# Closing steps of the second attention, moved from a stage of their own into the attention and the experts

**Profile.** The page is one execution under the profiler, slowest core; times in us unless marked ns, Lnnn a source line. Parts: engine busy times, 40 slices in busy tenths (PEclk is TensorE's granted clock), DMA queues, the critical chain, the costliest instruction groups (busy, mean ns, idle before and its releaser), DMA issues. The chain is left out here.

```text
span 1552.5 us, 19150 instructions
## 1 busy us (share of the span) xinstructions
PE 1158.0 (75%) x6868; PEld 417.8 (27%) x6870; DVE 859.5 (55%) x1242; ACT 805.4 (52%) x1295; POOL 156.1 (10%) x216
## 2 busy tenths in 40 slices
PE   6885988882644823779999999994533698888987
PEld 4452222211543511222222222220332112122222
DVE  3545777742421136577898988810265355655555
ACT  3441777770110101246677777784001587888886
POOL 2100000001122140120111110001010200000000
PEclk9987999996656956598999999997767799999999
DMA  5753122104303414243332242001600780827350
GB/s 193 228 176 91 53 63 68 53 33 132 112 15 91 129 40 143 75 99 74 82 70 51 61 88 54 14 7 41 137 14 0 162 178 8 175 50 160 72 123 14
DMA packets 100598, 133.06 MB, mean 86 GB/s; under 512 B 24537, under 2 KB 81280, under 8 KB 96280
## 3 DMA queue, kind: packets, MB, share of 16 engines
q1 hardware_dynamic: 97240, 124.02, 31.3%
q0 software_dynamic: 3264, 7.83, 1.6%
HBM read 93.72 MB, written 40.51 MB: 86 GB/s over the span
## 5 line engine op out<-in xcount | busy, mean ns | idle before, releaser
L1398 ACT ACTIVATE t_prob<-t_s 128x512 f32<-128x512 f32 (+4 forms) x848 | 419.1, 566 | 172.1 <-PE t_s L1510 169.1
L1440 DVE TENSOR_REDUCE t_part_max<-t_m 128x2 f32<-128x1024 f32 (+3 forms) x448 | 438.9, 1031 | 122.1 <-PE t_m L1559 78.0
L1861 ACT ACTIVATE x_hm<-x_pu,x_b 128x1024 f32<-128x1024 f32 x256 | 271.7, 1113 | 51.4 <-PE x_pu L1906 51.4
L1528 PE MATMUL t_o<-t_prob,t_vo 128*32 128x512 f32 (+4 forms) x1696 | 213.6, 576 | 10.1 <-POOL t_prob L1385 5.4
L1906 PE MATMUL x_pu<-x_h,x_w 32*128 32x512 f32 x1024 | 148.8, 651 | 35.9 <-ACT x_hm L1861 31.1
L1510 PE MATMUL t_s<-q,k 98*128 98x512 bf16 (+8 forms) x592 | 168.4, 367 | 6.5 <-ACT t_prob L1398 6.1
L1883 DVE SCALAR_TENSOR_TENSOR x_we<-x_pe,x_b,x_wb 128x512 f32<-128x512 f32 x120 | 90.1, 751 | 127.3 <-PE x_pe L1917 127.3
L1917 PE MATMUL x_pe<-x_hm,x_w 128*32 128x512 f32 x1024 | 137.3, 608 | 1.2 <-ACT x_hm L1861 1.2
L1559 PE MATMUL t_m<-k,q 48*128 48x512 bf16 (+4 forms) x640 | 109.8, 360 | 36.8 <-PEq L101 18.0
L1889 DVE TENSOR_TENSOR x_acc<-x_acc,x_we 128x512 f32<-128x512 f32 x120 | 83.1, 692 | 4.1
L1510 PE MATMUL t_s<-q,fast_k 99*128 99x512 bf16 (+3 forms) x256 | 79.0, 394 | 3.4 <-ACT t_prob L1398 3.2
(11 more groups left out here) (197 smaller groups left out, 1074.4 us busy)
## 6 DMA issues: line engine op xcount, KB each, us to landing
x_wb<-w_t SPq DMA_DIRECT2D x128, 256.0 KB, 14.7
sums<-t_osb SPq DMA_DIRECT2D x32, 256.0 KB, 2.5
q<-q_first SPq DMA_DIRECT2D x64, 96.0 KB, 2.3
q<-q_other SPq DMA_DIRECT2D x64, 96.0 KB, 2.4
k_other<-a_parts SPq DMA_DIRECT2D x12, 384.0 KB, 4.3
e_num<-sums SPq DMA_DIRECT2D x16, 256.0 KB
e_inv<-inverses SPq DMA_DIRECT2D x16, 256.0 KB
f_w<-in_L_ffn_W SPq DMA_DIRECT2D x16, 256.0 KB, 3.5
```

The source lines that it names most:

```text
L1398: nc.scalar.activation(prob[w % path.pbufs][0:rows, h, c:], scores[r % RING][0:rows, c:], ACT.Exp, scale=DH ** -0.5).then_inc(s.ring_free, 1)
L1440: nc.vector.tensor_reduce(part_max[:, :, pair, t, part], mx[g % 2][:, :, 0:end - c], AXIS.X, ALU.max).then_inc(s.taken, 1)
L1528: last = nc.tensor.matmul(out[32 * head:32 * head + 32, c:], vo[path.turn[u] % 2][0:rows, kt, head, :], prob[w % path.pbufs][0:rows, h, c: ...
L1861: nc.scalar.activation(hm[n % HB][:], pu[n % RING][:], ACT.Gelu, bias=hw.b1[:, e:e + 1]).then_inc(active, 1)
```

**Timings so far.**

| what | us |
|---|---|
| median of 3 runs | 1551.69 |
| profiled execution, its own time | 1553.97 |
| its span in the trace | 1552.5 |
| TensorE matmul busy | 1158.0 (75%) |
| VectorE busy | 859.5 (55%) |
| ScalarE busy | 805.4 (52%) |
| GpSimd busy | 156.1 (10%) |

**Task.**

```python
x = x + L0_attention(layernorm(x), ctx, mask)
x = x + L0_top1_experts(layernorm(x))
x = x + L1_attention(layernorm(x), ctx, causal)      # out @ Wo.T + bo
# L1_ffn, on layernorm(x):
h = x @ Wm + bm
t = h.reshape(2048 * 8, 32)
w = softmax(t @ expert_emb)
topw, topi = top_k(w, 2)
hmid = gelu(einsum('td,edi->tei', t, W1) + b1)
eo = einsum('tei,eio->teo', hmid, W2) + b2
out = (take(eo, topi) * topw).sum(1).reshape(2048, 256) @ Wo + bo
```

**Patch.** For blocks 0 to 2 the closing steps run inside the second attention, at fixed places (`CLOSING`, counted in chunks of the next block's plan; a chunk is one head's scores of one key tile); for block 3 they run inside the experts, at fixed groups (`CLOSING_IN_EXPERTS`). They take one block at a time. In the attention TensorE writes their results to the two PSUM buffers of the row maxima, taken in turn with those; in the experts to the buffer of the last projection. The copies out of PSUM, on ScalarE before, are made by VectorE; the product with the inverse sums is made by GpSimd, by VectorE before; GpSimd issues the loads and stores of these steps. The experts' weights are loaded during the attention. To make room in SBUF, some buffers get shorter lives, the router's loops are unrolled and its normalized rows are written where a copy put them before, its zeros are a smaller tile that is broadcast, and the gather uses one `rest` buffer for two. The core of the diff:

```diff
+    m.v1 = sb("v1", [P, KT, D], FP32)
...
-        zero = sb("zero", [P, T // P * D], FP32)
-        xn = [sb(f"xn{b}", [P, TT, D], FP32) for b in range(2)]
+        zero = sb("zero", [P, D], FP32)
...
-            with pool.Fori(0, NB // 2) as p:
+            for p in range(NB // 2):
...
-                    nc.scalar.copy(rows[:, bass.ds((p * 2 + b) * TT, TT), :], xn[b][:]).then_inc(kept, 1)
...
+TAILS_IN_ATTENTION = 3
+CLOSING = {"fetch": 12, "invert": 20, "keep": 24, "load": 30, "divide": 42, "out": 52, "stats0": 54, "stats1": 55,
+           "mean": 56, "root": 56, "norm": 63, "turn": 66, "hidden": 71, "logits": 78, "exp": 82, "gates": 104,
+           "send": 107} | {f"gate{n}": 85 + n for n in range(16)}
+CLOSING_IN_EXPERTS = {"fetch": 0, "invert": 1, "keep": 1, "load": 2, "divide": 3, "out0": 6, "out1": 7, "stats0": 8,
+                      "stats1": 8, "mean": 8, "root": 8, "norm": 9, "turn0": 10, "turn1": 11, "hidden0": 12,
+                      "hidden1": 13, "logits": 14, "exp": 14, "gates": 31, "send": 31
+                      } | {f"gate{n}": 15 + n for n in range(16)}
+class Closing:
+    TURNS = {"out": (0, 1), "turn": (2, 3), "hidden": (4, 5), "logits": (6,), "gates": (7,)}
...
+    def gpsimd(t, pool, j, name):
+        nc, d = t.nc, t.d
+        rows = slice(j * H, (j + 1) * H)
+        if name == "fetch":
+            sums = d["sums"].rearrange("(n u r) (a c) -> u r n a c", u=2, r=DH, a=P // H)[1, 0, rows]
+            pool.dma_start(t.sums[:], sums).then_inc(t.sums_in, 16)
+        elif name == "keep":
+            pool.wait_ge(t.inverted, j + 1)
+            pool.dma_start(d["inverses"].rearrange("n (a c) -> n a c", a=P // H)[rows], t.sums[:]).then_inc(t.inv_out, 16)
+        elif name == "load":
+            pool.wait_ge(t.inv_out, 16 * (j + 1))
+            if j:
+                pool.wait_ge(t.made, 8 * (j - 1) + 6)
+            src = d["sums"].rearrange("(j h u r) c -> j u h r c", h=H, j=NB, u=2)[j, 0]
+            inv = d["inverses"].rearrange("(j h r) c -> j h r c", h=H, r=1)[j]
+            for c in range(DC):
+                heads = slice(c * (H // DC), (c + 1) * (H // DC))
+                pool.dma_start(t.num[:, c, :], src[heads]).then_inc(t.x_in, 16)
+                pool.dma_start(t.inv[:, c, :], inv[heads].to_broadcast([H // DC, DH, TB])).then_inc(t.x_in, 16)
+        elif name == "divide":
+            if j == 0:
+                hold(pool, t.w_in, 16 * t.WEIGHTS, t.m.passed)
+            x = t.m.x[:, j * TT:(j + 1) * TT, :]
+            nc.gpsimd.tensor_tensor(x, x, t.bo[:].unsqueeze(1).to_broadcast([P, TT, D]), ALU.add).then_inc(t.biased, 1)
+            hold(pool, t.x_in, 16 * 2 * DC * (j + 1), t.m.passed)
+            nc.gpsimd.tensor_tensor(t.num[:], t.num[:], t.inv[:], ALU.mult).then_inc(t.divided, 1)
+        elif name == "root":
+            root(nc, pool, t.m, t.mv, t.ve, t.rstd, t.stats_ready, t.ve_ready, t.rstd_ready, j)
+        elif name == "send":
+            pool.wait_ge(t.taken, 8 * j + 8)
+            pool.dma_start(d["w_t"][j * P:(j + 1) * P, :], t.wT[:]).then_inc(t.stored, 16)
+    def scalar(t, act, j, name):
+        if name == "exp":
+            act.wait_ge(t.taken, 8 * j + 7)
+            t.nc.scalar.activation(t.key[:], t.l[:], ACT.Exp).then_inc(t.expd, 1)
+    def tensor(t, pe, j, n, to):
+        nc = t.nc
+        if n == 0 and j == 0:
+            pe.wait_ge(t.w_in, 16 * t.WEIGHTS)
+        if n < 2:
+            if n == 0:
+                pe.wait_ge(t.divided, j + 1)
+            for k in range(2):
+                at = (2 * n + k) * P
+                for c in range(DC):
+                    last = nc.tensor.matmul(to[:, k * D:(k + 1) * D], t.num[:, c, at:at + P], t.m.wo1[:, c, :],
+                                            start=c == 0, stop=c == DC - 1)
+        elif n < 4:
+            if n == 2:
+                pe.wait_ge(t.xn_ready, j + 1)
+            k = n - 2
+            for i in range(TT):
+                last = nc.tensor.transpose(to[:, i * P:(i + 1) * P], t.xn[:, i, k * P:(k + 1) * P], t.m.ident[:])
+        elif n < 6:
+            if n == 4:
+                pe.wait_ge(t.taken, 8 * j + 4)
+            k = n - 4
+            for c in range(DC):
+                last = nc.tensor.matmul(to, t.wm[:, c, k * P:(k + 1) * P], t.xT[:, c, :], start=c == 0, stop=c == DC - 1)
+        elif n == 6:
+            pe.wait_ge(t.taken, 8 * j + 6)
+            for i in range(TT):
+                for c in range(DC):
+                    at = (i * HM + c * t.HC) * E2
+                    last = nc.tensor.matmul(to[:, at:at + t.HC * E2], t.hw.h[:, j, c, i * P:(i + 1) * P], t.emb[:],
+                                            start=True, stop=True)
+        else:
+            pe.wait_ge(t.weighed, j + 1)
+            for i in range(TT):
+                last = nc.tensor.transpose(to[:, i * P:(i + 1) * P],
+                                           t.w[:, i * HM:(i + 1) * HM, :].rearrange("p h e -> p (h e)"), t.m.ident[:])
+        last.then_inc(t.made, 1)
...
+    def take(t, dve, j, n, of):
+        V = t.nc.vector
+        dve.wait_ge(t.made, 8 * j + n + 1)
+        if n < 2:
+            if n == 0:
+                dve.wait_ge(t.biased, j + 1)
+            x = t.m.x[:, j * TT + 2 * n:j * TT + 2 * n + 2, :].rearrange("p a d -> p (a d)")
+            ins = V.tensor_tensor(x, x, of, ALU.add)
+        elif n < 4:
+            ins = V.tensor_copy(t.xT[:, n - 2, :], of)
+        elif n < 6:
+            ins = V.tensor_scalar(t.hw.h[:, j, n - 4, :], of, t.bm[:, n - 4:n - 3], None, ALU.add)
+        elif n == 6:
+            logits = of.rearrange("p (g e) -> p g e", e=E2)
+            t.link(V.tensor_reduce(t.col[:, t.TOP, :], logits, AXIS.X, ALU.max))
+            dve.wait_ge(t.own, t.links)
+            ins = V.tensor_tensor(t.l[:], logits, t.wide(t.TOP), ALU.subtract)
+        else:
+            if j:
+                dve.wait_ge(t.stored, 16 * j)
+            ins = V.tensor_copy(t.wT[:], of)
+        ins.then_inc(t.taken, 1)
+    def vector(t, dve, j, name):
+        V = t.nc.vector
+        if name == "invert":
+            dve.wait_ge(t.sums_in, 16 * (j + 1))
+            V.reciprocal(t.sums[:], t.sums[:]).then_inc(t.inverted, 1)
+        elif name in ("stats0", "stats1"):
+            half = int(name[-1])
+            dve.wait_ge(t.taken, 8 * j + half + 1)
+            for n in (2 * half, 2 * half + 1):
+                ins = V.bn_stats(t.stats[:, n, :], t.x_tile(j, n))
+            t.link(ins)
+        elif name == "mean":
+            dve.wait_ge(t.own, t.links)
+            for n in range(TT):
+                ins = V.bn_aggr(t.mv[:, n, :], t.stats[:, n, :])
+            ins.then_inc(t.stats_ready, 1)
+        elif name == "norm":
+            dve.wait_ge(t.rstd_ready, j + 1)
+            for n in range(TT):
+                ins = V.tensor_scalar(t.xn[:, n, :], t.x_tile(j, n), t.mv[:, n, 0:1], t.rstd[:, n:n + 1],
+                                      ALU.subtract, ALU.mult)
+            ins.then_inc(t.xn_ready, 1)
...
+    def gate(t, dve, j, n):
+        V = t.nc.vector
+        if n == 0:
+            dve.wait_ge(t.expd, j + 1)
+            t.link(V.tensor_reduce(t.col[:, t.DEN, :], t.key[:], AXIS.X, ALU.add))
+            return
+        dve.wait_ge(t.own, t.links)
+        if n == 1:
+            t.link(V.reciprocal(t.col[:, t.DEN, :], t.col[:, t.DEN, :]))
+        elif n == 2:
+            t.link(V.tensor_tensor(t.w[:], t.key[:], t.wide(t.DEN), ALU.mult))
+        elif n in (3, 9):
+            t.link(V.tensor_reduce(t.col[:, t.TOP, :], (t.w if n == 3 else t.l)[:], AXIS.X, ALU.max))
+        elif n in (4, 10):
+            t.link(V.tensor_tensor(t.key[:], (t.w if n == 4 else t.l)[:], t.wide(t.TOP), ALU.is_equal))
+        elif n in (5, 11):
+            t.link(V.tensor_tensor(t.key[:], t.key[:], t.rank[:], ALU.mult))
+        elif n in (6, 12):
+            t.link(V.tensor_reduce(t.col[:, t.BEST, :], t.key[:], AXIS.X, ALU.max))
+        elif n in (7, 13):
+            t.link(V.tensor_tensor((t.first if n == 7 else t.second)[:], t.key[:], t.wide(t.BEST), ALU.is_equal))
+        elif n == 8:
+            t.link(V.scalar_tensor_tensor(out=t.l[:], in0=t.first[:], scalar=-2.0, in1=t.w[:],
+                                          op0=ALU.mult, op1=ALU.add))
+        elif n == 14:
+            t.link(V.tensor_tensor(t.first[:], t.first[:], t.second[:], ALU.add))
+        else:
+            V.tensor_tensor(t.w[:], t.w[:], t.first[:], ALU.mult).then_inc(t.weighed, 1)
...
+        self.steps = [[] for _ in self.slots]
+        for j in tails:
+            for name, off in CLOSING.items():
+                self.steps[self.first_chunk[QUADS * (j + 1)] + off].append((j, name))
+        self.uses, self.use_of = [], {}
+        for e in range(-1, self.first_chunk[-1]):
+            for u, n in self.early if e < 0 else self.slots[e]:
+                if n < len(self.pieces[u]):
+                    self.use_of[u, n] = len(self.uses)
```

(112 more changed lines are left out.)

256 lines of the change are left out of this document (93 added, 163 removed).

**Forecast.** A serial stage of 145 us between attention and experts was to dissolve, its work fitting mostly beside nearly full TensorE and VectorE: 1552 - 141 - 4 (warm clock) + 48 (attention) + 10 (experts) = 1465 us, range 1436 to 1500.

**Outcome.** Change in run time: +2.4%.

The kernel after takes 1593.62 us (median of 4 runs, 1589.57 to 1597.67), the kernel before 1555.47 in the same comparison: a ratio of 1.0243, 95% interval 1.0195 to 1.0291. The forecast was 1465 us, faster; the kernel is slower by 2.4%.

What follows compares the result with a forecast made beforehand.

Steps and rivals of the forecast that it cites:

- the overlap: Closing steps in attention and experts: TensorE's about 12 us a block paid, VectorE's about 18 us a block mostly beside it.
- The stage between attention and experts: Serial chain of 145 us from last attention copy to first expert matmul: 4 us stay, about 141 us go.
- The closing matmuls for three blocks: In the second attention: TensorE's closing work for three blocks, about 12 us each, counted as 36 us.
- The term of the attention: Second attention: 36 us for three blocks plus 12 us of TensorE or VectorE waiting in order for late data, +48 us.
- one stretch: Second of three attention stretches: TensorE busy 136 of 140 us, its 12 us paid in full, VectorE at 142 of 140.
- The last stretch that the prediction read: Third attention stretch: TensorE busy 135 and VectorE 81 of 155 us, so room was claimed on VectorE.
- The term of the experts: Experts: block 3's 12 us with a wait for first transfers costs about 10 us; TensorE arriving warm saves some 4.
- The way to end slower: Fixed places too early: TensorE waits out four chains, 180 us against 141, about 1590 us; slower by over 1%: 0.03.
- the unrolled router: The router's loops, unrolled by the change: claimed to give next to nothing.

**Why the prediction was wrong.**

**The main cause.** The stage's 143 us were saved, but its work cost 181 us where it was put: 93.5 in the attention and 87.4 in the experts, where 48 and 6 had been forecast. The step of the prediction that failed is the overlap: a block was to cost TensorE's 12 us of matmuls and little more, with VectorE's part and the transfers running beside them. Where steps were moved, the place turned out to be most of what they cost. With block 2's steps, from the projection on, moved to units of the attention in which VectorE had little or nothing to do, block 3 of the attention grew by 8.8 us over the kernel before and not by 22.5. With block 3's steps moved away from the gate loads in the experts and set at every second group, the experts took 370.0 us and not 425.0, and that kernel was 1.2% faster than the kernel before (ratio 0.9878, 0.9833 to 0.9923). The steps of blocks 0 and 1 were not moved.

**What was right.** The stage between attention and experts, forecast to shrink by 141 us, shrank by 142.9 (145.5 to 2.5). The closing matmuls for three blocks, forecast as 36 us, were busy 36.8.

**The term of the attention, 48 us forecast, 93.5 measured.** The prediction counted 36 us of TensorE for the three blocks, let VectorE's work of about 18 us a block run beside it, and added 12 us for waits. VectorE's work was sized rightly (60 us more busy in the attention, 320.3 to 380.5). What failed was the "beside". For one stretch the prediction itself had VectorE come to 142 of 140 us, and still charged TensorE's 12 us alone. The steps stood in units where both engines were already nearly full: in block 2's second unit TensorE had been busy 36.3 and VectorE 34.7 of 37.8 us, and the unit grew to 66.9. The last stretch that the prediction read, 155 us long, averaged such units of block 3 with its end, where VectorE was busy 8.5 of 33 us and 0 of 31. With 23.2 us of VectorE's gate chain (the short operations that choose the two experts) left out and all else kept, the attention was 23 us shorter; with 21.6 us of the closing matmuls left out and all else kept, 16 us. By these two prices (an estimate) 60 us of VectorE and 36.8 us of TensorE make 60 and 28, together 88, which is what blocks 1 to 3 grew by. This fits the two being paid one after the other; leaving out both at once was not tried.

Part of VectorE's price is the clock: it fell from 0.95 to 0.88 over the attention, and with the gate chain shortened it came back to 0.91, while with the closing matmuls shortened it stayed low, at 0.86. The price of the clock had been left out altogether: of the 93.5 us, 28 are matmuls that the kernel before has too and that ran at a lower clock, and 29 are added waits of TensorE. In block 2's second unit the granted clock fell to the lower of its two levels, 1.2 GHz, and stayed there for a while: it was 0.50 from 925 to 940 us, behind 10 us in which VectorE was busy 9.9 us and TensorE 6.8. The Trainium skill bears on this in "TensorE: Matmul & The Clock Gate", Part 1: the slow state is the default, and activity lifts it. The traces agree: the clock of the experts was 0.58 while TensorE waited and 1.00 in the stretches without closing steps.

**The term of the experts, +10 and -4 us forecast, +87.4 measured.** The prediction put block 3's 12 us of TensorE, with "a wait for its first transfers", at 10, and took off 4 because TensorE arrives warm. Little of the 4 shows: the first group of matmuls took 2.09 us in both kernels, where a group at full clock takes 1.14, and the first 20 us ran at a clock of 0.78 for 0.73. Three things made the 87:

- The transfers. The load of block 3's inverse sums was issued into the 48 gate loads (256 KB each, for the experts' blocks) and took up to 27.0 us, against 5.1 to 9.6 in the attention; TensorE stood 33.2 us, and its clock fell. With the gate loads held back the load took 4.9 to 7.1 us and the experts came down by 24 us. With the steps moved later, and their loads to a time without gate loads, they came down by 37.
- The one PSUM buffer. At consecutive groups each closing group waited 2.3 us for VectorE to empty it and pushed the next group back: 6.35 us a group for 2.37. With a plain group between them the experts came down by another 18 us.
- 32 us over the kernel before are left then. In them are 12.3 us of closing matmuls, some 6 us more for the other matmuls, at a clock of 0.96 for 0.98, and 14 us of added waits of TensorE. One of these waits, 6.0 us where the kernel before has none above 2.6, stands behind ScalarE: the exponential of the closing steps waits in order for VectorE and needs another table, so that ScalarE has no work of the experts from 1327.8 to 1335.5 us. What the parts cost by themselves was not tried.

The timeline of ScalarE at that place, in the kernel with block 3's steps later and at every second group:

```profile
1327.81 1.28 ACT L1167 ACT_TABLE_LOAD   x1
1333.52 0.63 ACT L1167 ACTIVATE w_key<-w_l 128x512 f32<-128x512 f32 x1 [4.43 <-DVE w_l L1235]
1334.17 1.28 ACT L2025 ACT_TABLE_LOAD   x1
1335.46 2.12 ACT L2025 ACTIVATE x_hm<-x_pu,x_b 128x1024 f32<-128x1024 f32 x2
```

**The way to end slower.** The prediction named it with 1590 us: fixed places that come too early, TensorE waiting out the chain of each block in order. The time was met (1593.62), but by luck: that way had all four blocks wait out their chains, 180 us in all, and only block 3, in the experts, did. In the attention TensorE waited 5.1 us in all for normalized rows and not at all for the division; what it paid there was VectorE's time.

**Left open.** The attention's block 0, which carries no closing steps, took 6 us more; with the gate loads held back it took 69.0 us and not 72.4, at a clock of 0.77 for 0.71, although nothing was changed there, so some of it varies by itself. The two moves, in the attention and in the experts, were not put together, and the steps of blocks 0 and 1 were not moved: in the kernel before VectorE was busy over 70% of every unit of the blocks behind them. The 5.3 us before the second attention, where the prediction had put the unrolled router at next to nothing, were not followed up; that point lies at 628.8 us in the one trace of the kernel before and at 630.3 to 638.0 in the seven of the changed kernels.

**What to carry to other kernels.**

A stage that is hidden in another can cost its work on every engine that is full there, unit by unit: read the free time in the windows of the very place, not as a mean over the stage, and add up the engines where two of them are full and hand work to each other. Look at what the DMA engines carry at that moment, and leave room between two uses of one buffer, since an engine that works in order passes every wait on to the work behind it. And a stand of TensorE can cost more than its length: in this attention it waited 29 us longer, and the matmuls that had been there before took 28 us longer at the lower clock.

**What the runs showed of the hardware.**

An operation on VectorE that reads two tiles of SBUF stood until the last of four operations in a row on GpSimd was done. Timeline of the kernel after:

```profile
1337.16 9.30 POOL L2005 TENSOR_TENSOR x<-x,x_bo 128x1024 f32<-128x1024 f32 x4
...
1339.45 7.57 DVE L2055 TENSOR_TENSOR x_acc<-x_acc,x_we 128x512 f32<-128x512 f32 x1
...
1347.71 0.69 DVE L2055 TENSOR_TENSOR x_acc<-x_acc,x_we 128x512 f32<-128x512 f32 x1
```

The addition of 128x512 took 7.57 us where it takes 0.69 else, and ended 0.6 us after the last of GpSimd's four (1346.46). The Trainium skill states such a contention in "SBUF — State Buffer", section "Who interferes with whom": an operation of VectorE with two SBUF inputs contends with one of GpSimd that reads SBUF, because its second input comes through a read interface that the two share. The trace agrees, and shows that VectorE can wait through several operations of GpSimd; TensorE then waited 3.9 us for VectorE.
